# Edge statistics spread by a matmul, sources' blocks by one rounding product, first loads in ScalarE's queue, and weight splits in slices

## The diff under test

- The statistics no longer go through DRAM. VectorE multiplies an 80 x 80 identity by each column of `gmin` and `gspan` (four products into `stat_g`, 80 x 2 x 160), and one matmul with a matrix of ones puts the sum over the 80 partitions, that is all 160 lows and 160 spans, on every partition in PSUM (`stat_ps`), from where VectorE reads them.
- The source's block was counted by nine comparisons; now one product writes it as an integer: `src/125 - 62/125`, rounded in the conversion to int32.
- The loads of the first node tile and of the two halves of the GCN weights move from SyncE's queue, behind the statistics, to the head of ScalarE's queue.
- Each split of a weight half is done in 8 slices of 128 x 512: the copy of slice k is issued before the subtraction of slice k-1. Before, it was one copy and one subtraction of 128 x 4096 (for the second GCN half, two of each).

```diff
@@ -75,7 +75,6 @@
         x1_d, x2_d, h1_d, x3_d = (dram(n, [NODES, DIM]) for n in ("x1_d", "x2_d", "h1_d", "x3_d"))
         counts_d = dram("counts_d", [P, NODES * TILES], U16)
         alo_d = dram("alo_d", [TILES, 2, P, TILES * P // 2])
-        stat_d = dram("stat_d", [2, GROUPS])
 
         def rows(ap):
             return ap.rearrange("(t p) d -> t p d", p=P)
@@ -122,7 +121,7 @@
         counts = at("counts", [P, (NODES + WIN) * TILES], U16, Z0)
         o = Z0 + 25504
         src_p = at("src_p", [P, CHUNKS], F32, o)
-        src_b = at("src_b", [P, CHUNKS], F32, o + 1280)
+        stat_g = at("stat_g", [80, 2, GROUPS], F32, o + 1280)
         key = at("key", [P, CHUNKS], F32, o + 2560)
         iota = at("iota", [P, WCOLS], BF16, o + 3840)
         dinv2 = at("dinv2", [P, TILES], F32, o + 4352)
@@ -131,9 +130,8 @@
         src_i = at("src_i", [P, CHUNKS], I32, o + 4864)
         dst_i = at("dst_i", [P, CHUNKS], I32, o + 6144)
         gdst = at("gdst", [80, 2, 2 * P], I32, o + 7424)
-        base_b = at("base_b", [P, GROUPS], F32, o + 10880)
-        base_r = at("base_r", [1, GROUPS], F32, o + 11520)
-        span_r = at("span_r", [1, GROUPS], F32, o + 12160)
+        blk_i = at("blk_i", [P, CHUNKS], I32, o + 10880)
+        base_r = at("base_r", [1, GROUPS], F32, o + 12160)
         addr = at("addr", [1, GROUPS], I32, o + 12800)
         steps_r = at("steps_r", [1, MAX_ROUNDS], F32, o + 13440)
         over_r = at("over_r", [1, MAX_ROUNDS], F32, o + 13664)
@@ -171,6 +169,7 @@
         ident = at("ident", [P, P], F32, C0)
         row_no = at("row_no", [P, 1], F32, C0 + 512)
         ones = at("ones", [P, 1], F32, C0 + 544)
+        ones_g = at("ones_g", [80, P], F32, S0 + 12576)
         dinv = at("dinv", [P, TILES], F32, C0 + 576)
         root = at("root", [P, TILES], F32, C0 + 640)
         deg_inv = at("deg_inv", [P, TILES], F32, C0 + 704)
@@ -185,7 +184,7 @@
 
         ps = [ctx.enter_context(nc.psum_tensor(f"ps{i}", [128, 512], F32)) for i in range(8)]
 
-        t_ps, p_ps, hist_ps, deg_ps = ps[0:2], ps[2:5], ps[5:8], ps[7]
+        t_ps, p_ps, hist_ps, deg_ps, stat_ps = ps[0:2], ps[2:5], ps[5:8], ps[7], ps[4]
 
         def p_bank(t, h):
 
@@ -202,9 +201,8 @@
         p_free = sem("p_free")
         dstep = sem("dstep")
         edges_in = sem("edges_in")
-        stat_out = sem("stat_out")
         stat_ready = sem("stat_ready")
-        stat_in = sem("stat_in")
+        stat_done = sem("stat_done")
         iota_done = sem("iota_done")
         const_done = sem("const_done")
         rounds_ready = sem("rounds_ready")
@@ -235,7 +233,6 @@
         gcn_w_landed = [sem(f"gcn_w_landed{i}") for i in range(2)]
         w_turn = sem("w_turn")
         w_hi_made = sem("w_hi_made")
-        part_hi_made = sem("part_hi_made")
         part_ready = sem("part_ready")
         w_ready = sem("w_ready")
         pass_done = sem("pass_done")
@@ -305,24 +302,9 @@
             sp.dma_start(src_i[:], src_c).then_inc(edges_in, 16)
             sp.dma_start(dst_i[:], dst_c).then_inc(edges_in, 16)
 
-            sp.wait_ge(stat_ready, 1)
-            with nc.allow_non_contiguous_dma(reason="160 numbers"):
-                for i, t in enumerate((gmin, gspan)):
-                    sp.dma_start(stat_d[i].rearrange("(a g) -> g a", a=2), t[:]).then_inc(stat_out, 16)
-            sp.wait_ge(stat_out, 32)
-            sp.dma_start(base_b[:], stat_d[0].partition_broadcast(P)).then_inc(stat_in, 16)
-            sp.dma_start(base_r[:], stat_d[0:1, :]).then_inc(stat_in, 16)
-            sp.dma_start(span_r[:], stat_d[1:2, :]).then_inc(stat_in, 16)
-            for t in range(TILES):
-                if t:
-
-                    sp.wait_ge(y_ready, t)
+            for t in range(1, TILES):
+                sp.wait_ge(y_ready, t)
                 sp.dma_start(xin[0][:], x_t[t]).then_inc(x_landed, 16)
-                if t == 0:
-
-                    for h in range(HALVES):
-                        sp.dma_start(w_raw[h][:], gcn_w[:, h * HALF:(h + 1) * HALF].rearrange("(k p) n -> p k n", p=128))\
-                            .then_inc(gcn_w_landed[h], 16)
 
             def load_bias(m, b, h):
                 if m:
@@ -456,10 +438,15 @@
 
             def split(n, i):
 
-                nc.gpsimd.tensor_copy(w_hi[i][:], w_raw[i][:]).then_inc(w_hi_made, 1)
-                pool.wait_ge(w_hi_made, n + 1)
-                nc.gpsimd.tensor_tensor(out=w_lo[i][:], in0=w_raw[i][:], in1=w_hi[i][:].bitcast(F32),
-                                        op=ALU.subtract).then_inc(w_ready, 1)
+                for k in range(KC + 1):
+                    if k < KC:
+                        nc.gpsimd.tensor_copy(w_hi[i][:, k], w_raw[i][:, k]).then_inc(w_hi_made, 1)
+                    if k:
+
+                        pool.wait_ge(w_hi_made, n * KC + k)
+                        last = nc.gpsimd.tensor_tensor(out=w_lo[i][:, k - 1], in0=w_raw[i][:, k - 1],
+                                                       in1=w_hi[i][:, k - 1].bitcast(F32), op=ALU.subtract)
+                last.then_inc(w_ready, 1)
 
             def weights(n, i, source, landed):
 
@@ -479,15 +466,16 @@
             split(0, 0)
 
             pool.wait_ge(gcn_w_landed[1], 16)
-            first, rest = slice(0, KC // 2), slice(KC // 2, KC)
-            nc.gpsimd.tensor_copy(w_hi[1][:, first], w_raw[1][:, first]).then_inc(part_hi_made, 1)
-            pool.wait_ge(part_hi_made, 1)
-            nc.gpsimd.tensor_tensor(out=w_lo[1][:, first], in0=w_raw[1][:, first], in1=w_hi[1][:, first].bitcast(F32),
-                                    op=ALU.subtract).then_inc(part_ready, 1)
-            nc.gpsimd.tensor_copy(w_hi[1][:, rest], w_raw[1][:, rest]).then_inc(w_hi_made, 1)
-            pool.wait_ge(w_hi_made, 2)
-            nc.gpsimd.tensor_tensor(out=w_lo[1][:, rest], in0=w_raw[1][:, rest], in1=w_hi[1][:, rest].bitcast(F32),
-                                    op=ALU.subtract).then_inc(w_ready, 1)
+            for k in range(KC + 1):
+                if k < KC:
+                    nc.gpsimd.tensor_copy(w_hi[1][:, k], w_raw[1][:, k]).then_inc(w_hi_made, 1)
+                if k:
+                    pool.wait_ge(w_hi_made, KC + k)
+                    last = nc.gpsimd.tensor_tensor(out=w_lo[1][:, k - 1], in0=w_raw[1][:, k - 1],
+                                                   in1=w_hi[1][:, k - 1].bitcast(F32), op=ALU.subtract)
+                if k == KC // 2:
+                    last.then_inc(part_ready, 1)
+            last.then_inc(w_ready, 1)
 
             pool.wait_ge(dmax_ready, 1)
             nc.gpsimd.partition_all_reduce(dmax_all[:], dmax[:], P, bass.bass_isa.ReduceOp.max).then_inc(dmax_done, 1)
@@ -532,6 +520,10 @@
                     act.wait_ge(p_full, 2 * t + 2)
                     act.activation(z_raw[:, t, h * HALF:(h + 1) * HALF], p_bank(t, h)[0:P, :], ACT.Copy).then_inc(p_free, 1)
 
+            act.dma_start(xin[0][:], x_t[0]).then_inc(x_landed, 16)
+            for h in range(HALVES):
+                act.dma_start(w_raw[h][:], gcn_w[:, h * HALF:(h + 1) * HALF].rearrange("(k p) n -> p k n", p=128))\
+                    .then_inc(gcn_w_landed[h], 16)
             act.wait_ge(const_done, 2)
 
             act.activation(std[1][:], ones[:], ACT.Sqrt)
@@ -680,23 +672,26 @@
             V.tensor_reduce(gmin[:], gdst[:], AX.X, ALU.min)
             step(V.tensor_reduce(gspan[:], gdst[:], AX.X, ALU.max))
             step(V.tensor_tensor(gspan[:], gspan[:], gmin[:], ALU.subtract))
-            dve.sem_inc(stat_ready, 1)
             dve.wait_ge(iota_done, 3)
+            V.memset(ones_g[:], 1.0)
+            V.memset(ones[:], 1.0).then_inc(const_done, 1)
             V.tensor_scalar(ident[:], iota[:, 0:P], row_no[:], None, ALU.is_equal).then_inc(const_done, 1)
-            V.memset(ones[:], 1.0).then_inc(const_done, 1)
-            step(V.tensor_copy(src_p[:], src_i[:]))
-            step(V.tensor_scalar(src_b[:], src_p[:], float(P), None, ALU.is_ge))
-            for b in range(2, TILES):
-                step(V.scalar_tensor_tensor(src_b[:], src_p[:], float(P * b), src_b[:], ALU.is_ge, ALU.add))
-            V.scalar_tensor_tensor(src_p[:], src_b[:], float(-P), src_p[:], ALU.mult, ALU.add)
-            step(V.tensor_copy(key[:], dst_i[:]))
-            step(V.scalar_tensor_tensor(key[:], key[:], float(TILES), src_b[:], ALU.mult, ALU.add))
-            dve.wait_ge(stat_in, 48)
+            dve.wait_ge(const_done, 2)
+            for i, stat in enumerate((gmin, gspan)):
+                for a in range(2):
+                    last = V.tensor_scalar(stat_g[:, i, 80 * a:80 * a + 80], ident[0:80, 0:80], stat[:, a:a + 1], None, ALU.mult)
+            last.then_inc(stat_ready, 1)
+
+            step(V.tensor_scalar(blk_i[:], src_i[:], 1.0 / P, -(P // 2) / P, ALU.mult, ALU.add))
+            V.scalar_tensor_tensor(src_p[:], blk_i[:], float(-P), src_i[:], ALU.mult, ALU.add)
```

(12 more changed lines are left out.)

## The computation

```python
x = x + gcn(layernorm(x), edges)       # h = x @ W; sum of h[src]*dinv[src]*dinv[dst] by dst, with self loops; + b; relu
x = x + lstm(layernorm(x))             # one step from zero state: sigmoid/tanh gates of x @ W.T + b
x = x + sage(layernorm(x), edges)      # two layers: h @ W_self + mean of neighbours @ W_neigh + b, relu between
x = x + experts(layernorm(x))          # softmax gate, threshold 0.1; out += w[:, e] * (x @ expert_w[e] + expert_b[e])
```

## Where the time went without the edit

| | before |
|---|---|
| time, median of 3 runs | 2540.47 us (2538.39 to 2544.73) |
| span of the profiled execution | 2525.3 us |
| PE busy | 2274.4 us (90%) |
| DVE busy | 824.6 us (33%) |
| ACT busy | 492.2 us (19%) |
| POOL busy | 439.2 us (17%) |
| w_lo subtraction, 128x4096 (POOL, L461) | x31, mean 9049 ns |
| w_hi rounding, 128x4096 (POOL, L459) | x31, mean 3609 ns |

### Profiler output for the unedited kernel

One profiled execution on the slowest core, in us unless ns is written; L12 is line 12 of the kernel. 1 busy time (PEld: TensorE's weight loads), 2 busy tenths in 40 slices (PEclk: granted clock), 3 DMA queues, 4 the chain that ended last, 5 costly groups with the idle time before them and its releaser, 6 DMA issues.

```text
span 2525.3 us, 24642 instructions
## 1 busy us (share of the span) xinstructions
PE 2274.4 (90%) x9830; PEld 1779.0 (70%) x9830; DVE 824.6 (33%) x1575; ACT 492.2 (19%) x829; POOL 439.2 (17%) x105
## 2 busy tenths in 40 slices
PE   1899775998994899989999998999999999999998
PEld 0577564776773777767877776866777777777777
DVE  6998535443343611122221215712111111111111
ACT  2896442310111221122221222200000000000000
POOL 4000102222220220210212200231222232222220
PEclk9999897999997899999999998998999999999999
DMA  3001322113112221212322223100001100000002
GB/s 92 27 33 69 97 91 102 61 53 99 42 58 92 87 80 50 76 48 96 112 74 82 69 67 127 43 34 0 34 33 45 55 33 33 33 33 33 33 33 81
DMA packets 52931, 154.27 MB, mean 61 GB/s; under 512 B 3340, under 2 KB 3797, under 8 KB 52713
## 3 DMA queue, kind: packets, MB, share of 16 engines
q1 hardware_dynamic: 36998, 90.09, 10.9%
q0 software_dynamic: 15840, 62.92, 7.2%
HBM read 124.27 MB, written 28.73 MB: 61 GB/s over the span
## 4 chain that ended last, share of the span: by engine, by line
PE 68%; DMA 18%; DVE 8%; ACT 2%; issue 2%; SPq 1%; DVEq 0%; ACTq 0%
PE ps L1053 58%; DMA x_d<-xo 7%; DMA a<-counts_d 5%; PE ps L1134 3%; PE ps L1136 2%; ACT a_hi L570 2%; PE ps L1064 2%; DMA xin<-x_d 2%; DVE hot_k L723 1%; PE ps L1249 1%; DVE counts L732 1%; DVE xo L934 1%; DMA bias<-lstm_b 1%; DVE xin L830 1%; PE ps L1166 1%
## 5 line engine op out<-in xcount | busy, mean ns | idle before, releaser
L1053 PE MATMUL ps<-w_hi,xt_hi 128*125 128x512 f32 x2560 | 1033.6, 404 | 49.5 <-DVE xt_lo L876 26.8
L1053 PE MATMUL ps<-w_lo,xt_hi 128*125 128x512 f32 x2560 | 1017.4, 397 | 0.0
L1053 PE MATMUL ps<-w_hi,xt_lo 128*125 128x512 f32 x2560 | 1015.7, 397 | 0.0
L1053 PEld LDWEIGHTS ps<-w_hi,xt_hi 128*125 128x125 f32 x2560 | 480.3, 188 | 174.5 <-issue 46.1
L1053 PEld LDWEIGHTS ps<-w_hi,xt_lo 128*125 128x125 f32 x2560 | 479.2, 187 | 121.7
L1053 PEld LDWEIGHTS ps<-w_lo,xt_hi 128*125 128x125 f32 x2560 | 479.8, 187 | 112.3
L996 DVE SCALAR_TENSOR_TENSOR acc<-ps,lg,acc 125x512 f32<-125x512 f32 x160 | 120.1, 751 | 743.4 <-PE ps L1053 742.8
L461 POOL TENSOR_TENSOR w_lo<-w_raw,w_hi 128x4096 fp32r<-128x4096 f32 x31 | 280.5, 9049 | 11.1 <-issue 8.5
L1134 PE MATMUL ps<-z_hi,a_hi 125*125 125x512 f32 x400 | 166.2, 415 | 37.1 <-ACT a_hi L570 35.4
L459 POOL CAST w_hi<-w_raw 128x4096 fp32r<-128x4096 f32 x31 | 111.9, 3609 | 313.7 <-DMA w_raw<-expert_w 137.5
L570 ACT ACTIVATE a_hi<-a 125x1250 fp32r<-125x1250 uint16 x40 | 102.6, 2565 | 326.7 <-DMA a<-counts_d 326.7
(11 more groups left out here) (138 smaller groups left out, 1425.8 us busy)
## 6 DMA issues: line engine op xcount, KB each, us to landing
w_raw<-expert_w POOLq DMA_DIRECT2D x16, 2048.0 KB, 8.6
x_d<-xo SPq DMA_DIRECT2D x60, 250.0 KB
w_raw<-lstm_w POOLq DMA_DIRECT2D x6, 2048.0 KB, 11.2
a<-counts_d SPq DMA_DIRECT2D x40, 305.2 KB
xo<-x_d SPq DMA_DIRECT2D x40, 250.0 KB
xin<-x_d SPq DMA_DIRECT2D x18, 500.0 KB
w_raw<-sage_wn POOLq DMA_DIRECT2D x4, 2048.0 KB, 10.6
w_raw<-sage_ws POOLq DMA_DIRECT2D x4, 2048.0 KB, 11.6
```

The lines of the kernel that those rows point to most:

```text
L1053: last = mm(dst[0:P, :], xt[:, t, k, :], w[i][:, k, :], start=k == 0 and n == 0, stop=k == KC - 1 and n == 2)
```

## On the chip

New time over old: 0.9736, so faster.

The changed kernel takes 2470.61 us (median of 4 runs, 2467.06 to 2477.10) against 2539.43 us for the kernel before (4 runs, 2536.69 to 2544.73): a ratio of 0.9736, with a 95% interval of 0.9704 to 0.9768.

A forecast was written before the change was run, and what follows sets the result against it. TensorE was taken to bound the kernel late in the run, the change acting mostly elsewhere. Opening 13 us, splits in the opening 14 us and later splits 17 us sum to 44 us, so 2496 us, range 2470 to 2518.

The forecast's parts named there:

- An earlier start, 13 us: Opening, before the histogram matmul: statistics' DRAM wait and comparison ladder go, first tile lands sooner, edges later; net about 13 us.
- Splits in the opening, 14 us: Opening, GpSimd's splits beside VectorE: slices give back somewhat under half of TensorE's 34.9 us wait for one-hots, 14 us.
- Splits later, 17 us: Stages after the opening: shorter VectorE stalls at two or three places on the path, smaller ones in the LSTM, some 17 us.
- The GCN's output addition, counted as one of those on the path: GCN's output: an 8.34 us stall would shrink to a slice's wait, about 1.1 us at most; part of the 17 us.
- The expert passes gain nothing: Expert passes, late in the run where TensorE bounds the kernel: no gain from the change.
- The way to the other side: Splits drag on through frequent turns with VectorE, weights and edges late, TensorE waits: about 2560 us; chance of slower 0.03.

## Review

### Why the prediction was right and where it was not

The main cause of the measured outcome is the slicing of the weight splits. With the slices alone the kernel went from 2533.0 us to 2473.4 us; with all of the change but the slices it took 2526.3 us. A VectorE addition or product whose operands all lie in the on-chip memory that GpSimd works on, and that starts beside a GpSimd instruction, stands still until that one ends: a one-hot of 0.25 us had lasted 8.47 us beside a subtraction of 8.85 us. With the split in 8 slices the subtraction lasts 1.3 us, and the longest stall of the LSTM's output addition went from 9.42 us to 1.82 us. The Trainium skill states the mechanism on its page "SBUF — State Buffer", section "Who interferes with whom": VectorE and GpSimd share a pair of ports that one holds for its whole instruction while the other is fully blocked. The traces of this case agree, with 8.47 us beside 8.85 us whole, and an addition of 0.7 us that lasted 1.8 us at most beside slices of 1.3 us.

The prediction (2496 us, range 2470 to 2518; 2470.6 us were measured, at the range's lower end) had this mechanism and the direction, but its three terms were mis-sized: 13 us for an earlier start and 14 us for the splits in the opening were too much, 17 us for the splits later was too little. The two traces show 12.8 us for the whole opening and 37.1 us for all behind it; with the slices alone the trace is shorter by 6.9 us in the opening and by 51.4 us behind it.

- **An earlier start, 13 us: it was nothing.** The prediction took 10.2 us for the statistics' trip through DRAM, 4.2 us for the eight comparisons and 3.7 us for the first tile, less 1.5 us for the new products, and charged "3 us" because the edge loads now share the DMA engines with the weights. That charge was 10.9 us: VectorE's first work on the edges began at 17.06 us instead of 6.12 us. The first histogram matmul started at 28.4 us instead of 27.9 us. With the same loads issued behind the edges in the same queue, the edges were there at 6.61 us and the first histogram matmul started at 14.6 us, 13.3 us earlier than before, and the first GCN product some 24 us earlier; that kernel's ratio to the kernel before is 0.9698 instead of 0.9736. The new statistics path is thus worth its price, and the move of the loads to the head of a second queue, beside the edges, gave it away. The Trainium skill's page "DMA: Bandwidth & Descriptors", section "Issuing engines are not separate DMA queues", says that transfers run on the same 16 DMA engines and interleave whichever engine issued them. The traces agree, by those 17.06 us against 6.61 us.
- **Splits in the opening, 14 us: 6.9 us with slices alone.** The prediction gave back "somewhat under half" of TensorE's wait of 34.9 us for the one-hots. That wait is the sum over the whole histogram; only 26.9 us of it lie before the first GCN product, and with the slices alone 22.3 us were left there. While GpSimd splits, the histogram moves in step with it, one group per 1.78 us (one copy and one subtraction), where free groups, in the run with the loads behind the edges, began at 14.59, 15.52 and 16.49 us, less than 1 us apart; and GpSimd's work itself grew from 12.7 to 15.8 us a half. All of the change but the slices gave 6.5 us in the opening, by a way that the prediction didn't name: with the earlier loads the splits began at about 18.7 us instead of 36.2 us and were over sooner, so that more of the histogram ran free of them.
- **Splits later, 17 us: 37.1 us (51.4 us with the slices alone).** The prediction counted two or three stalls and called those of the LSTM smaller. They were the larger ones: the stages around the two LSTM output halves gained 10.3 and 9.6 us, the two stages whose transposes wait for a normalization 6.8 and 6.9 us, everything else together 3.5 us. The LSTM's output addition stands in a chain of transfers: its result is stored from one of two buffers, the next residual is loaded into that buffer, the next addition waits for it, and behind the last additions the bias of the next gate is loaded (after the second half, SAGE's input). TensorE waits for that bias to be added. The chain in the changed kernel, at the end of the first output half (start us, us, what):

```profile
...
589.08 4.91 DMA xo<-x_d
...
594.08 1.61 DVE xo L929
...
596.00 7.04 DMA bias<-lstm_b
...
603.06 0.70 DVE cell L896
...
603.80 30.93 PE ps L1048 x120
...
```

  In the kernel before three instructions of that half were caught (a product of 3.56 us, additions of 9.42 and 8.49 us, instead of 0.69 us each). From its first bias addition to its last output addition the half took 80.8 us, and 67.5 us in the changed kernel: 13.3 us for 19.4 us of stalls. Of these 13.3 us the stage kept 10.3 us, for the 120 matmuls behind the bias took 30.9 us instead of 28.2 us, at a granted clock of 0.90 instead of 1.00 of full speed.
- **The GCN's output addition, counted as one of those on the path: it gave 2.4 us.** Its stall of 8.34 us went, but VectorE's wait for the residual loads in front of that line grew from 46.5 us to 59.6 us. In the trace before the stalled addition stands on the chain of work that ended last; in the changed kernel nine stores, one behind another, stand there instead. From the first of the 20 additions to the last it took 136.4 us before and 134.1 us with the slices alone, 137.4 us with all of the change but the slices and 135.0 us with all of it: the slices gave 2.4 us in both pairs. The stage still became 2.4 us longer (165.9 to 168.3 us), because its first addition came 10.5 us after its start instead of 7.4 us, with its first 28 matmuls taking 8.1 us at a granted clock of 0.79 instead of 6.5 us at 1.00. The slices aren't the reason (7.5 us with the slices alone, 10.5 us with all but the slices); what is stays open.
- **The expert passes gain nothing: right.** 835.7 us before, 833.9 us after; TensorE is busy for 98% of that stretch.
- **The way to the other side, slices that drag on until the weights come late, with the edges late as well: the edges were late, the weights weren't.** A split takes GpSimd some 3 us longer, but a pass over a half lasts over 50 us and its load about 9 to 11 us.

That the sum of the terms, 44 us, lay near the 49.9 us of the traces is thus partly an accident of errors in opposite ways: 27 us for an opening that gave 12.8 us, 17 us for the rest that gave 37.1 us. The timed runs differ by 68.8 us, over half again as much as the sum, and 19 us of that lie outside the two traces.

### What to carry to other kernels

An engine that is off the path and 17% busy can still set the end, if its long instructions make another engine's short ones stand still; look for the same instruction with a median of 0.7 us and a maximum of 8 us, and cut what it stands beside into pieces no longer than the stall you can afford. Whether such a stall costs its length is read from what follows it: in the LSTM's chain of store, load and add most of it was paid, and in the GCN's output, where queued stores set the pace, 2.4 us of 8 us. Loads that start early in a second queue aren't free when a small load is on the path: put the small one first in the same queue, as the run with the loads behind the edges did, and measure when it lands.

### What the runs showed of the hardware

- Which VectorE instructions stood still was not a matter of their length. Those with two inputs in on-chip memory, and the one-input products from there to there, did: the LSTM output addition up to 9.42 us, the normalization up to 8.40 us, one-hots up to 8.47 us. Those that read one of their two inputs from PSUM, where TensorE writes its products, didn't, nor did the sums for the mean and variance, which read one input (0.68 us at 29.86 us in the changed kernel, beside a subtraction). In the kernel before, beside a subtraction of 9.40 us that began at 493.58 us, a bias addition from PSUM took 0.69 us, and the next multiplication, with both inputs in on-chip memory, 6.46 us:

```profile
...
495.62 0.69 DVE L901 TENSOR_TENSOR tmp<-ps,bias 125x512 f32<-125x512 f32 x1 [1.59 <-PE ps L1053]
...
497.07 6.46 DVE L927 TENSOR_TENSOR cell<-cell,tmp 125x512 f32<-125x512 f32 x1 [0.76 <-ACT tmp L609]
...
```

- The four small products of the statistics, 0.2 us each when GpSimd is quiet, took 12.7 us in all where they met one whole copy and one whole subtraction.
- 468 KB of edges, alone on the DMA engines, were there at 6.1 us; with 4.5 MB issued beside them from another queue at 17.1 us, when the first weight half had nearly landed too (its split began at 18.96 us).
- The granted clock of TensorE rose in the four stages that became shorter, from 0.92, 0.93, 0.83 and 0.92 to 0.97, 0.95, 0.86 and 0.97 of full speed, and fell in the opening from 0.99 to 0.89. TensorE's busy time stayed nearly the same in all of them (55.1 and 54.7 us in the first), so the stages got shorter by the waits. In the opening the changed kernel's clock stood at its lower level, 0.50 of full speed (1.2 of 2.4 GHz), from 55 to 65 us, after TensorE had been busy for 5.7 of the 19 us from 28 to 47 us. In the kernel before it had been busy for 4.5 us in the same 19 us, and the clock stood at 1.00 from 55 to 65 us, so what lowered it stays open.
